# Issuing the softmax scales' transfers from ScalarE's queue instead of SyncE's

## The diff under test

The two functions that issue a pair's four transfers move from SyncE's program to ScalarE's, with their waits. In ScalarE's program, a slot ends with the exponential of two slots later; behind it come now, one slot after VectorE's transposition, the two writes to DRAM, and, one slot later still, the two reads.

```diff
 # SyncE's program, period(p)
                 for u in range(UNITS):
-                    if u - 1 in p.at.turn and runs(p.phase, p.at.turn[u - 1]):
-                        s, pair = seq_of(p.n, p.at.turn[u - 1])
-                        scale_out(s, int(pair))
...
-                    if u - 2 in p.at.turn and runs(p.phase, p.at.turn[u - 2]):
-                        s, pair = seq_of(p.n, p.at.turn[u - 2])
-                        scale_in(s, int(pair))
 # ScalarE's program
+            def scale_out(n, p):
+
+                k = n * NP + p
+                act.wait_ge(scale_turned_ready, k + 1)
+                if k >= 2:
+                    act.wait_ge(scale_t_ready[p % 2], 32 * (k // 2))
+                for a in range(2):
+                    nc.scalar.dma_start(scale_rows[p % 2, a].rearrange("(i c) -> i c", i=QUADRANTS),
+                                 scale_turned[a:P:QUADRANT, p % 2, :]).then_inc(scale_rows_ready, 16)
+
+            def scale_in(n, p):
+
+                k = n * NP + p
+                act.wait_ge(scale_rows_ready, 32 * (k + 1))
+                if k >= 2:
+                    act.wait_ge(heads_scaled, k - 1)
+                for a, own in enumerate((LOW, HIGH)):
+                    src = scale_rows[p % 2, a]
+                    nc.scalar.dma_start(scale_t[own, p % 2, :], bass.AP(src.tensor, src.offset, [[0, FD], [1, T]]))\
+                        .then_inc(scale_t_ready[p % 2], 16)
...
                         exp_step(p.n, u + 2)
                     elif p.phase != "last":
                         exp_step(p.n + 1, u + 2 - UNITS)
+                    if u - 1 in p.at.turn and runs(p.phase, p.at.turn[u - 1]):
+                        s, pair = seq_of(p.n, p.at.turn[u - 1])
+                        scale_out(s, int(pair))
+                    if u - 2 in p.at.turn and runs(p.phase, p.at.turn[u - 2]):
+                        s, pair = seq_of(p.n, p.at.turn[u - 2])
+                        scale_in(s, int(pair))
```

More of the change, by code:

```diff
@@ L622, in place_k @@
                     sp.dma_start(k_twice[other, p % 2, a, :].bitcast(fp32), k_hi[own, :].bitcast(fp32)).then_inc(placed, 16)
[L624 to L643, removed]
             def place_gate(n):
```

## The program it belongs to

```python
def ffn(x, Wq, Wkv, Ws, Wo, bo):            # x: layer-normed, (8, 512, 128); H = 8 heads, DH = 64
    s = sigmoid(x @ Ws)
    vals, idx = top_k(s, 3)
    gate = zeros_like(s).at[bi, ti, idx].set(vals)          # (8, 512, H)
    q = (x @ Wq).reshape(b, t, H, DH).transpose(0, 2, 1, 3)
    k, v = split_heads(x @ Wkv)
    attn = softmax(einsum('bhid,bhjd->bhij', q * DH**-0.5, k), axis=-1)
    out = einsum('bhij,bhjd->bhid', attn, v)
    proj = einsum('bhtd,hde->bhte', out, Wo) + bo[None, :, None, :]
    return einsum('bhte,bth->bte', proj, gate)

x = x + attn_a(layernorm(x)); x = x + ffn(layernorm(x))
x = x + attn_b(layernorm(x)); x = x + ffn(layernorm(x))
```

## The kernel as it stood

| | before |
|---|---|
| time, median of 3 runs (lowest to highest) | 1164.74 us (1164.24 to 1165.35) |
| profiled execution: time | 1164.09 us |
| profiled execution: span | 1162.4 us |
| TensorE matmuls busy | 1085.8 us (93%) |
| VectorE busy | 843.5 us (73%) |
| ScalarE busy | 811.5 us (70%) |
| GpSimd busy | 424.9 us (37%) |
| mean granted TensorE clock | 0.982 of full |

### One profiled run, no edit

One profiled execution on the slowest core, in us unless ns is written; L12 is line 12 of the kernel. 1 busy time (PEld: TensorE's weight loads), 2 busy tenths in 40 slices (PEclk: granted clock), 3 DMA queues, 4 the chain that ended last, 5 costly groups with the idle time before them and its releaser, 6 DMA issues.

```text
span 1162.4 us, 18294 instructions
## 1 busy us (share of the span) xinstructions
PE 1085.8 (93%) x6268; PEld 762.1 (66%) x6268; DVE 843.5 (73%) x1737; ACT 811.5 (70%) x1941; POOL 424.9 (37%) x337
## 2 busy tenths in 40 slices
PE   7659898898999989899999999999999999999998
PEld 5546575665756657566776766677676767767665
DVE  6886977969788697886666766666776667666553
ACT  3356766766767667667868786786878678687774
POOL 7774838658295683940201002020100202020000
PEclk9799999999999999999999999999999999999999
DMA  4023433334333334243344333433444343344431
GB/s 127 0 64 93 102 84 91 83 84 100 91 84 96 88 92 100 69 107 84 90 104 109 93 87 96 107 93 96 110 101 102 89 111 90 89 110 108 122 97 43
DMA packets 74702, 107.15 MB, mean 92 GB/s; under 512 B 18008, under 2 KB 25200, under 8 KB 74608
## 3 DMA queue, kind: packets, MB, share of 16 engines
q1 hardware_dynamic: 74608, 105.97, 37.2%
HBM read 20.19 MB, written 2.36 MB: 19 GB/s over the span
## 4 chain that ended last, share of the span: by engine, by line
PE 65%; DVE 14%; ACT 11%; POOL 5%; issue 3%; SPq 1%; DMA 0%; DVEq 0%; POOLq 0%; ACTq 0%
PE heads_out L1742 15%; PE turned L1727 14%; PE scores L1719 8%; PE scores L1720 7%; ACT probs L981 5%; PE side L1757 5%; DVE s_o L1392 4%; DVE neg_max L1255 3%; ACT probs_t L987 3%; PE misc L1670 3%; POOL a_prod L578 2%; PE misc L1672 2%; PE misc L1671 2%; PE side L1787 1%; PE side L1798 1%
## 5 line engine op out<-in xcount | busy, mean ns | idle before, releaser
L1255 DVE TENSOR_REDUCE neg_max<-scores 128x1 f32<-128x512 f32 x512 | 343.9, 678 | 175.1 <-PE scores L1720 173.8
L987 ACT ACTIVATE probs_t<-turned 128x512 f32<-128x512 f32 x512 | 309.1, 604 | 181.6 <-PE turned L1727 179.7
L981 ACT ACTIVATE probs<-scores,neg_max 128x512 f32<-128x512 f32 x512 | 357.1, 697 | 85.2 <-DVE neg_max L1255 83.3
L1727 PE MATMUL turned<-ident,probs 128*128 128x128 f32 x2048 | 314.9, 277 | 30.8 <-ACT probs L981 29.5
L1727 PEld LDWEIGHTS turned<-ident,probs 128*128 128x128 f32 x2048 | 249.7, 141 | 114.8 <-ACT probs L981 60.9
L1719 PE MATMUL scores<-k_lo,q_rows 128*128 128x512 f32 x512 | 252.3, 493 | 1.6 <-DMA k_twice<-k_hi 0.9
L1742 PE MATMUL heads_out<-probs_t,v_sb 128*64 128x512 f32 x1008 | 230.2, 598 | 0.0
L1720 PE MATMUL scores<-k_twice,q_rows 128*128 128x512 f32 x512 | 205.5, 401 | 0.0
L779 POOL TENSOR_TENSOR scale<-gate,recip 128x8 f32<-128x8 f32 x63 | 13.6, 216 | 407.8 <-DVE recip L1263 407.8
L1742 PEld LDWEIGHTS heads_out<-probs_t,v_sb 128*64 128x64 f32 x1008 | 66.8, 136 | 118.3 <-issue 117.5
L1719 PEld LDWEIGHTS scores<-k_lo,q_rows 128*128 128x128 f32 x512 | 99.1, 194 | 60.1 <-issue 55.5
(11 more groups left out here) (225 smaller groups left out, 1465.7 us busy)
## 6 DMA issues: line engine op xcount, KB each, us to landing
q_rows<-q_hi SPq DMA_DIRECT2D x126, 256.0 KB, 3.8
k_twice<-k_hi SPq DMA_DIRECT2D x252, 128.0 KB, 2.4
q_rows<-q_lo SPq DMA_DIRECT2D x126, 128.0 KB, 3.9
scale_t<-scale_rows SPq DMA_DIRECT2D x126, 128.0 KB, 2.9
scale_rows<-scale_turned SPq DMA_DIRECT2D x126, 2.0 KB
out_dram<-x_all SPq DMA_DIRECT2D x7, 256.0 KB, 2.4
gate_t<-gate_turned SPq DMA_DIRECT2D x64, 12.0 KB
x_all<-in_L_attn_a_x_dram SPq DMA_DIRECT2D x2, 256.0 KB, 3.2
```

Source lines behind the costliest of these rows:

```text
L981: nc.scalar.activation(probs[:, u % 4, :], scores[u % 3][:, :], ACT.Exp, bias=neg_max[:, u:u + 1], accum_out=row_sum[:, u:u + 1]).then_inc ...
L987: nc.scalar.activation(probs_t[:, h % 4, :, t * P:(t + 1) * P], turned[u % 2][:, :].rearrange("p (c q) -> p c q", c=NT), ACT.Copy)\
L1255: nc.vector.tensor_reduce(neg_max[:, u:u + 1], scores[u % 3][:, :], AX.X, ALU.max, negate=True)\
L1727: last = nc.tensor.transpose(tile_of(turned[u % 2], c), probs[:, u % 4, c * P:(c + 1) * P], ident[:, :])
```

## Forecast, written ahead of the run

The prediction took TensorE as the bound (1085.8 of 1162.4 us busy), ScalarE next. Nothing won on SyncE and 70 x 0.2 = 14 us lost on ScalarE, on about 1164 us, gave 1178 us, range 1164 to 1208.

## Timing with the edit

Change in run time: +2.7%.

The kernel became slower: 1196.01 us, median of 3 runs (1193.56 to 1198.57), against 1164.74 us. The ratio is 1.0269, with a 95% interval of 1.0242 to 1.0297. That is 31.3 us more, where 13.3 us more had been forecast.

A forecast was written before the change was run, and what follows sets the result against it.

The forecast's parts named there:

- the wait for the rows would mostly be over: On ScalarE's queue before the reads: rows should mostly have reached DRAM a slot later; no term in the sum.
- issues overlap with the exponential: ScalarE's sequencer issues during exponential and accumulator read, leaving about 0.2 us a block; without overlap, 1.1 us; overlap held likelier.
- 70 exposed blocks: Of 126 two-issue blocks on ScalarE, 70 not absorbed beside value products: 14 us with overlap, 77 us without.
- the exponential and the accumulator's read: On ScalarE, the time that issues could run beside: 0.70 + 0.22 = 0.92 us.
- nothing to win on SyncE: SyncE's 252 issues, 139 us in all, lie off the path; VectorE waited once for scales, 0.2 us.
- the price of an issue: One issue takes 0.53 or 0.58 us at the median; a pair's two blocks take about 1.06 and 1.16 us.
- the wait for the transposed scales: On ScalarE's queue: should mostly be over, as VectorE makes the scales before the maximum the preceding exponential needs.
- The strongest way to no loss: Complete overlap, and the exponentials' lead absorbs the remaining 0.2 us each time: 1164 us, perhaps 1163; within 0.2%: chance 0.20.
- two-slot lead of the exponentials: ScalarE's exponentials run two slots ahead, which could take up the remaining 0.2 us of each block.

## Looking back

### Why the prediction was wrong

**The main cause.** The kernel lost 31.3 us because the four transfers of a pair hold up ScalarE's queue, and with it the exponentials and copies that stand behind them and that TensorE needs. Two parts can be told apart. The larger, 18.0 us, is what 252 issues on that queue cost without the wait for the rows. The other, just under half of the loss, 13.9 us, is the wait for the scale rows to land in DRAM: with the reads taking rows that had landed long before, and all else in place, the kernel took 1182.14 us instead of 1196.01. The first part had been forecast, at 14 us; the second had been put at nothing, and it is most of the miss.

**Failed: that the wait for the rows would mostly be over when ScalarE comes to it a slot later.** The prediction gave it no term in the sum. A slot takes 2.27 us on average, and with that the step would have held, since the rows needed about 1.7 us from the end of the second write's issue (624.69 to 626.40 in one such place). But where ScalarE is behind, its queue passes the copy and the exponential between writes and reads on to the engine at once: without the wait the reads were issued 0.18 us after the writes' issues ended. So the queue stands for the difference, and the copy behind the reads came 1.58 us late, against 0.16 us with the wait gone. Moving the reads one slot later, with each pair's own rows, gave 1180.42 us, 15.6 us less than with the wait.

**Not considered: TensorE's clock.** In four of seven periods with attention B (a period is one feed-forward layer of one sequence), after the standstill at the third pair of heads, pair 2, the granted clock fell to half. TensorE had stood for 1.74 to 1.78 us in all seven. The four stretches with a fall lost 2.8 to 3.5 us each, the three without one 2.2 us; that is about 3.8 us in all. With the wait gone the clock stayed at 1.00 in all seven places, so these 3.8 us should be contained in the 13.9. Their share was seen in the traces, and not isolated by a run.

**Right in mechanism, and near in size partly by luck: issues overlap with the exponential, some of it exposed.** The forecast was 0.2 us for each of 70 exposed blocks, 14 us; the kernel without the wait lost 18.0 us. Both factors were off, and in part made up for each other. A block of two issues leaves about 0.4 us (0.39 behind the writes, 0.43 behind the reads when a slot later): the exponential and the accumulator's read had been added as 0.92 us, but they overlap in the trace and last 0.79 us (603.01 to 603.80 in the kernel before). At that size 18.0 us would be 45 exposed blocks (18.0 / 0.4) and not 70. And the blocks did not share the loss alike: with pair 2's transfers in the last nine periods put back on SyncE the kernel took 1177.66 us, so 18 of 126 blocks carried 18.4 of the 31.3 us, wait included. That is where ScalarE, after attention B's exponentials, runs without a gap before the change, so that a delay passes to TensorE. Nor does all of the 18.0 us seem to have reached TensorE through the exponentials: in the kernel without the wait, transfers of the keys, which SyncE issues and which wait for a copy on ScalarE, stand in the chain in 9 places with 32.3 us, against one with 2.4 us before. The prediction had no such path; what it cost is open.

The Trainium skill, page "Advanced Engine Details and Errata", section "Sequencer Loop", says that other engine instructions can still be read and queued while a control instruction is being executed. No run here shows such queueing behind an issue to be of use: the copy behind the two writes of the rows, which waited for no other engine, began only at 624.74, 0.05 us after the second issue ended. What had been passed on before ran beside the issue (an exponential from 623.57, an issue from 623.63).

**Right: nothing to win on SyncE, the price of an issue, and the wait for the transposed scales.** VectorE's 0.2 us of waiting for scales was all the waiting for these transfers that the trace of the old place shows. Relief for SyncE alone was not run. Issues took 0.519 and 0.566 us at the median on ScalarE, 0.528 and 0.578 on SyncE. In the place looked at the writes began 0.06 us after the exponential's start, so the transposition was done. The Trainium skill, page "DMA: Bandwidth & Descriptors", section "Issuing engines are not separate DMA queues", says that spreading issues over engines saves only the time of initiating. The runs agree as far as they go: no gain from the time saved on SyncE shows, and the writes alone on ScalarE cost 5.7 us (1169.85 against 1164.19).

**The strongest way to no loss did not come about.** It held that the overlap would be complete and that the two-slot lead of the exponentials would take up what is left. In the periods with attention A much was absorbed, as only 4.5 us were lost up to pair 0 of period 7; where ScalarE runs without a gap it was not. That the lead is what absorbed it is likely, and no run shows it.

### What to carry to other kernels

A wait that costs nothing on an idle queue can stop the work behind it on the queue of a computing engine, and where that engine had no slack here it cost its whole length. Before moving a chain of dependent transfers (write, wait, read) to a computing engine, compare the landing time in the trace with the time at which that engine's queue, and not its data path, reaches the wait; where the engine is behind, the two can lie a slot apart. And average the slack nowhere: look for the stretch in which the engine runs without a gap, for there a delay is not absorbed (here 9 of 63 pairs held 18.4 of 31.3 us).

### What the runs showed of the hardware that had not been expected

- An issue from ScalarE's queue runs beside the activation that was passed on before it: the issue started 0.06 us after the exponential, and 1.06 us of issuing left 0.39 us of standstill.
- The queue ran ahead of the engine, nearly a slot in one place: with the wait gone, reads that stand behind a copy and an exponential were issued 0.13 us after that copy began (626.24 against 626.11) and before that exponential began (626.60).
- A standstill of ScalarE of about 1.6 us was followed by a fall of TensorE's granted clock to 0.50 in four of seven like places, and the loss there was 2.8 to 3.5 us instead of 2.2 us.
- Single issues on ScalarE's queue took up to 1.91 us against a median of 0.57 us; the kernel before had one of 1.84 us on SyncE's. What lengthens them was not tried.
